# A decoder layer on one core: how batch 0's similarity is summed, in what order its first projections run, who scales the down weights, and batch 1's output projection by tiles

### What is the reference?

```python
# first stage, for each batch
Xn = layernorm(X, gamma, beta)
Q, K, V = split(Xn @ W_in + b_in)
K, V = rotary(K, 128), rotary(V, 128)
A = 0.5 * sum_tokens(K / norm(K) * V / norm(V)) + 0.5      # one gate per feature
x = LN(2 * X + (A * Q) @ W_out + b_out)
# second stage
probs = softmax(clip(where(mask, q @ k.T / 4, -1e4), -50, 50))
delta = clip(residual_scale, 0, 0.3) * (probs @ v @ Wo.T + bo)
x = LN(x + layernorm(delta, ln_gamma, ln_beta))
# third stage
h = silu((x @ gate_w.T) * gate_s) * ((x @ up_w.T) * up_s)
x = LN(x + (h @ down_w.T) * down_s)
```

### What was edited?

Batch 0's similarity is computed as batch 1's was: DVE weights the products of the two token tiles and adds them, and PE sums with a column of ones. The second half of K's feature tile 1 goes ahead of the similarity, V tile 0 goes ahead of y, and K/V projection (1, 1) is parted around the transposes of x1. The residual sum of batch 0 moves behind the z scaling on DVE. The scaling of the down weights moves from DVE (six instructions) to POOL (four of 128x768), ahead of the root of batch 1's LayerNorm; POOL also scales the gain row by the residual scale, once. In batch 1's loop the scores' product order by halves changes, the output projection of batch 0 runs by token tiles, and the LayerNorms behind it too, with a root for each tile. DVE's splitting of q (1, 1) moves to the end of batch 0's loop, and the three steps that turn the heads all stand behind batch 1's step 0. ACT's second piece of down weights moves from step 5 to step 7.

```diff
 # order of the jobs, and PE's own
-        (("a", 0), [7]), (("zt", 1, 0), [5]), (("zt", 1, 1), [6]), (("y", 0), [0]), (("kv", 1, 0), [2]), (("v", 0, 0), [7]), (("v", 0, 1), [4]), (("x1t", 0), [6]), (("kv", 1, 1), [0]),
+        (("a", 0), [7]), (("zt", 1, 0), [5]), (("zt", 1, 1), [6]), (("v", 0, 0), [7]), (("y", 0), [0]), (("kv", 1, 0), [2]), (("v", 0, 1), [4]), (("kv", 1, 1), [0]), (("x1t", 0), [6]),
...
-            first_k(1, [0])
+            first_k(1)
             similarity(0)
             transpose_z(1)
-            first_k(1, [1])
+            pe.wait_ge(loaded["wv"], 16)
+            first_v(0)
             y_proj(0)
             z_transposed(1)
             kv_proj(1, 0)
-            pe.wait_ge(loaded["wv"], 16)
-            first_v(0)
             first_v(1)
+            kv_proj(1, 1, [0])
             transposes(("x1t", 0), x1, x1_ready[0], 2)
-            kv_proj(1, 1)
+            kv_proj(1, 1, [1])
...
             def similarity(b):
                 begin("a", b)
-                pe.wait_ge(prod_ready[b], 2)
-                pe.wait_ge(pair_ready[b], 1)
-                if b > 0:
-                    pe.wait_ge(ones_ready, 1)
-                    pe.wait_ge(prod_summed, 1)
+                pe.wait_ge(ones_ready, 1)
+                pe.wait_ge(prod_summed, b + 1)
                 for c in range(DC):
...
-                    for t in range(TT):
-                        last = nc.tensor.matmul(ps[:, bank("a", b), c:c + 1], kv_prod[:, b, t, P * c:P * (c + 1)],
-                                                pair_inv[:, b, t:t + 1], start=(t == 0), stop=(t == TT - 1))
+                    last = nc.tensor.matmul(ps[:, bank("a", b), c:c + 1], kv_prod[:, b, 0, P * c:P * (c + 1)],
+                                            ones_col[:], start=True, stop=True)
 # DVE, head
             products(0)
-            first_residual(0)
+            weighted_products(0)
             tokens_out(1)
             gate_rows(0)
             z_scale(1)
+            first_residual(0)
             first_residual(1)
 # POOL
+            def scale_down(n):
...
+                run = slice(DOWN_RUN * n, DOWN_RUN * (n + 1))
+                shape = [P, DOWN_RUN, D]
+                link(nc.gpsimd.tensor_tensor(
+                    down_sb[:, run], down_sb[:, run],
+                    col[:, C_US + DOWN_RUN * n:C_US + DOWN_RUN * (n + 1)].unsqueeze(2).to_broadcast(shape), ALU.mult))
+                nc.gpsimd.tensor_tensor(down_sb[:, run], down_sb[:, run],
+                                        row[:, R_DS:R_DS + D].unsqueeze(1).to_broadcast(shape),
+                                        ALU.mult).then_inc(down_scaled, 1)
...
             low(gate_hl, gate_sb[:], gate_low_ready)
+            for n in range(FC // DOWN_RUN):
+                scale_down(n)
+            scale_gain()
             inverse_root(1)
 # PE, a unit of two steps
                 if u + 1 < B * UNITS:
                     scores(*divmod(u + 1, UNITS))
+                if u - UNITS - 1 in range(TT):
+                    out_proj(0, ("delta", 0, u - UNITS - 1), [u - UNITS - 1])
 # DVE, side jobs of the loop
-                    if b == 0 and s == 6:
-                        scale_down(0)
...
                     if b == 0 and s == 15:
-                        scale_down(1)
-                    if b == 1 and s == 4:
                         split_q_high(1, 1)
                         split_q_low(1, 1)
-                    if b == 1 and s == 1:
+                    if b == 1 and s == 0:
                         turn_pv(0, 1)
-                    if b == 1 and s == 2:
                         normalise_heads(0, 1)
+                        turn_heads(0, 1)
                     if b == 1 and s == 3:
-                        turn_heads(0, 1)
+                        cross_moments(0)
+                        cross_centre(0)
                     if b == 1 and s == 5:
-                        delta_moments(0)
+                        cross_sum(0)
+                        second_moments(0)
+                        cross_moments(1)
                     if b == 1 and s == 6:
-                        delta_centre(0)
+                        cross_centre(1)
                     if b == 1 and s == 7:
-                        stream2_sum(0)
+                        cross_sum(1)
                     if b == 1 and s == 8:
-                        stream2_stats(0, 0)
-                    if b == 1 and s == 9:
-                        stream2_stats(0, 1)
-                        stream2_variance(0)
+                        second_moments(1)
 # ACT, side jobs of the loop
                     if b == 1 and s == 5:
                         down_negative(0)
+                    if b == 1 and s == 7:
                         down_weights(1)
```

More of the change, by code:

```diff
@@ L46 @@
 HL_PAIRS = ((0, 0), (0, 1), (1, 0))
+SCORE_PAIRS = ((0, 0), (1, 0), (0, 1))
 C_GAMMA, C_BETA, C_BIN, C_BQ, C_BK, C_GS, C_US, C_RS, C_HALF, C_PART = 0, 2, 4, 6, 8, 10, 16, 22, 23, 25
@@ L74, in side_jobs @@
                 5: [(("q", 1, 0), 4), (("v", 1, 2), 6)], 6: [(("q", 1, 1), 5)]}.get(w, [])
-    return {1: [(("delta", 0), 7)], 6: [(("x2t", 0), 2)]}.get(w, [])
+    return {6: [(("x2t", 0), 2)]}.get(w, [])
 def score_banks(b, s):
@@ L84, in weighed_in @@
 def weighed_in(u):
+    if u in (UNITS - 1, UNITS):
+        return [2 * u - 1, 2 * u, 2 * u + 1] if u < UNITS else [2 * u]
     return [n for n in (2 * u - 1, 2 * u) if n >= 0]
@@ L108, in plan @@
             jobs += scores_of(u + 1)
+        if u - UNITS - 1 in range(TT):
+            jobs += [(("delta", 0, u - UNITS - 1), [7])]
         for n in weighed_in(u):
@@ L147, in decoder_layer @@
         rstd = sb("rstd", [P, B, TT])
-        rstd_rs = sb("rstd_rs", [P, B, TT])
         z = sb("z", [P, B * TT, D])
@@ L240, in decoder_layer @@
         hidden_high_ready, hidden_low_ready = sem("hidden_high_ready"), sem("hidden_low_ready")
-        stats_taken = sem("stats_taken")
+        lg_ready = sem("lg_ready")
         last_stats, last_mean = sem("last_stats"), sem("last_mean")
@@ L351, in low, with scale_gain @@
                 nc.gpsimd.dma_start(hl[1][:], raw, accum_op=ALU.add).then_inc(ready, 16)
+            def scale_down(n):
+                pool.wait_ge(loaded["col"], 16)
+                pool.wait_ge(loaded["down"], 16)
+                pool.wait_ge(loaded["late_row"], 16)
+                run = slice(DOWN_RUN * n, DOWN_RUN * (n + 1))
[6 more added lines that the diff above has]
+                                        ALU.mult).then_inc(down_scaled, 1)
+            def scale_gain():
+                pool.wait_ge(loaded["late_row"], 16)
+                pool.wait_ge(res_ready, 2)
+                nc.gpsimd.tensor_tensor(row[:, R_LG:R_LG + D], row[:, R_LG:R_LG + D],
+                                        res2[:, 0:1].to_broadcast([P, D]), ALU.mult).then_inc(lg_ready, 1)
             def x1_shifted(b):
@@ L377, in _, with inverse_root_of @@
             x1_shifted(1)
-            pool.wait_ge(res_ready, 2)
-            def after_cross(b):
+            def inverse_root_of(b, t):
                 uses[0] += 1
                 pool.wait_ge(var_ready, uses[0])
[L382 to L387, removed]
+                nc.gpsimd.tensor_tensor(rstd[:, b, t:t + 1], var_eps[:, b, t:t + 1], power[:, 0:1],
+                                        ALU.pow).then_inc(rstd_ready, 1)
+            for t in range(TT):
+                for _ in ("cross", "second"):
+                    inverse_root_of(0, t)
             pool.wait_ge(down_negated, FC // DOWN_RUN)
             low(down_hl, down_sb[:], down_low_ready)
-            after_cross(1)
+            inverse_root(1)
             inverse_root(1)
@@ L594, in link @@
                 dve.wait_ge(dve_step, steps[0])
-            roots, root_of = [0], [0] * B
+            roots, root_of, root_of_tile = [0], [0] * B, [0] * TT
             def moments(b, src, scale=1.0):
@@ L730, in split_q_low @@
                 ins.then_inc(q_low_ready, 1)
[L731 to L737, removed]
             def split_bo():
@@ L797, in turn_heads @@
                 if b > 0:
-                    dve.wait_ge(*filled("delta", b - 1))
+                    dve.wait_ge(*filled("delta", b - 1, TT - 1))
                 nc.vector.transpose(ctx_out_t[:, c, :],
@@ L803, in delta_moments, with cross_moments, cross_centre, cross_sum @@
                 moments(b, lambda t: ps[:, bank("delta", b), D * t:D * (t + 1)], scale=res2[:, 1:2])
+            def cross_moments(t):
+                dve.wait_ge(*filled("delta", 0, t))
+                link(nc.vector.bn_stats(stats[:, 0, t, :], ps[:, bank("delta", 0, t), D * t:D * (t + 1)]))
+                link(nc.vector.bn_aggr(mean_var[:, 0, t, :], stats[:, 0, t, :]))
+                nc.vector.tensor_scalar(var_eps[:, 0, t:t + 1], mean_var[:, 0, t, 1:2], res2[:, 1:2], EPS,
+                                        ALU.mult, ALU.add).then_inc(var_ready, 1)
+                roots[0] += 1
+                root_of_tile[t] = roots[0]
```

(108 more changed lines are left out.)

### What does the profiler show before the change?

How to read it: one execution, slowest core, us unless ns; L and a number is a source line. 1 busy time by engine, 2 the same in 40 slices (tenths; PEclk the granted TensorE clock), 3 DMA queues, 4 the chain that set the end, 5 groups by cost and what they waited for, 6 DMA issues and landing times. The chain is left out here.

```text
span 110.7 us, 2264 instructions
## 1 busy us (share of the span) xinstructions
PE 102.3 (92%) x842; PEld 71.0 (64%) x842; DVE 87.6 (79%) x217; ACT 74.7 (67%) x112; POOL 26.1 (24%) x41
## 2 busy tenths in 40 slices
PE   6999999999999999999988998999999999999930
PEld 6846567657656665767535553533789998999820
DVE  0736995898888859889899999979979897637572
ACT  3223988968688978889879979999742352444620
POOL 7204942856252000650000003030111130200000
PEclk9999999999999999999999999999999999999997
DMA  3999999999809900089000000000077000020002
GB/s 81 280 280 334 315 418 402 302 327 232 213 7 201 178 3 6 0 157 174 6 0 0 0 6 0 0 0 6 0 145 142 6 0 0 0 95 0 6 0 95
DMA packets 8058, 12.22 MB, mean 110 GB/s; under 512 B 880, under 2 KB 5360, under 8 KB 8048
## 3 DMA queue, kind: packets, MB, share of 16 engines
q1 hardware_dynamic: 6336, 8.13, 22.4%
q0 software_dynamic: 1280, 3.80, 18.2%
q10 hardware_dynamic: 432, 0.15, 0.5%
HBM read 7.75 MB, written 0.52 MB: 75 GB/s over the span
## 5 line engine op out<-in xcount | busy, mean ns | idle before, releaser
L525 ACT ACTIVATE weights<-ps,mask_bias 128x1024 f32<-128x1024 f32 x32 | 33.9, 1112 | 6.0 <-PE ps L1155 5.4
L840 DVE TENSOR_SCALAR weights<-weights 128x1024 f32<-128x1024 f32 x32 | 21.6, 684 | 3.5 <-ACT weights L525 3.4
L1168 PE MATMUL ps<-weights,v_sb 128*32 128x256 f32 x256 | 17.8, 386 | 0.3 <-DVE weights L840 0.3
L1168 PEld LDWEIGHTS ps<-weights,v_sb 128*32 128x32 f32 x256 | 6.3, 108 | 9.8 <-DVE weights L840 3.9
L331 POOL TENSOR_TENSOR rstd<-var_eps,power 128x2 f32<-128x2 f32 x6 | 5.3, 886 | 24.1 <-DVE var_eps L603 19.5
L1155 PE MATMUL ps<-q_high,k_high 32*128 32x512 f32 x64 | 8.1, 490 | 1.5 <-ACT weights L525 0.9
L486 ACT ACTIVATE hidden_high<-silu 128x512 fp32r<-128x512 f32 x6 | 3.8, 632 | 8.3 <-DVE silu L913 6.0
L565 ACT ACTIVATE silu<-ps,col 128x256 f32<-128x256 f32 (+1 forms) x12 | 5.0, 466 | 5.8 <-PE ps L1020 5.8
L1060 PE MATMUL ps<-w_in_sb,z_t 128*128 128x512 f32 x16 | 7.9, 624 | 0.0
L1155 PEld LDWEIGHTS ps<-q_high,k_high 32*128 32x128 f32 x64 | 3.3, 181 | 7.1 <-issue 6.8
L1020 PE MATMUL ps<-x_high,gate_high 128*128 128x256 f32 x24 | 7.1, 294 | 0.2 <-issue 0.2
(11 more groups left out here) (169 smaller groups left out, 258.2 us busy)
## 6 DMA issues: line engine op xcount, KB each, us to landing
ctx_sb<-ctx_t SPq DMA_DIRECT2D x2, 512.0 KB, 7.3
w_in_sb<-w_in SPq DMA_DIRECT2D x3, 256.0 KB, 3.4
gate_sb<-gate_t SPq DMA_DIRECT2D x1, 768.0 KB, 10.7
down_sb<-down_t SPq DMA_DIRECT2D x1, 768.0 KB, 18.2
gate_low<-gate_sb POOLq DMA_DIRECT2D x1, 768.0 KB, 7.0
down_low<-down_sb POOLq DMA_DIRECT2D x1, 768.0 KB, 5.8
row<-rows SPq DMA_DIRECT2D x1, 640.0 KB, 9.3
up_sb<-up_t SPq DMA_DIRECT2D x1, 640.0 KB, 13.0
```

The lines of the kernel that those rows point to most:

```text
L525: nc.scalar.activation(weights[:, (e - 1) % NE], ps[:, k0:k0 + 2, :].rearrange("p a (h s) -> p (a h) s", h=2), ACT.Exp, scale=SCORE_SCALE, ...
L840: nc.vector.tensor_scalar(w, w, E_HIGH, E_LOW, ALU.min, ALU.max).then_inc(clipped, 1)
L1168: last = nc.tensor.matmul(ps[32 * j:32 * (j + 1), bank("pv", b, c), S * half:S * (half + 1)], v_sb[:, b * KT + kt, (2 * c + half) * HG + j ...
```

### What were the times without the change?

| what | before |
|---|---|
| time, median of 3 runs (lowest to highest) | 112.75 us (112.39 to 114.17) |
| profiled execution: its own time, and its span in the trace | 112.46 us, 110.7 us |
| PE, DVE, ACT, POOL busy over the span | 102.3, 87.6, 74.7, 26.1 us |
| head part, up to the first exponential | 0 to 28.70 us |
| 28.70 to 48.00 us (19.30): PE, DVE, ACT busy | 19.30, 15.87, 17.01 us |
| 48.00 to 60.00 us (12.00): PE, DVE, ACT busy | 11.51, 11.49, 10.21 us |
| 66.00 to 78.00 us (12.00): PE, DVE, ACT busy | 11.03, 10.78, 11.47 us |
| 78.00 to 98.00 us (20.00): PE, DVE, ACT busy | 19.70, 15.77, 8.09 us |
| DVE scaling the down weights, three tiles, at 41.14 and at 57.16 us | 1.27 and 1.26 us |
| down weights: load issued at 11.93 us, lands after | 18.2 us |
| ACT between the exponentials, at 63.47 and 64.20 us (down weights) | 0.84 and 0.84 us |

### What was expected?

PE was to pace the head, batch 0's loop and the feed-forward, ACT batch 1's loop. Gains of 0.4 + 0.68 = 1.1 us, with nothing to 0.5 us charged for POOL, gave 111.8 us, between 110.6 and 114.0.

### Did it help?

New time over old: 1.0482, so slower.

| kernel | median (lowest to highest) | ratio to before, 95% interval |
|---|---|---|
| before | 112.85 us (112.2 to 128.1, 6 runs) | 1 |
| changed | 118.21 us (117.07 to 120.1, 6 runs) | 1.0482 (1.0406 to 1.0557) |

The changed kernel is 4.8% slower. Its profiled execution took 118.32 us with a span of 116.4 us, beside 112.46 and 110.7 before. The ratio leaves out runs that were disturbed, such as the one of 128.1 us.

A forecast was written before the change was run, and what follows sets the result against it.

The forecast's parts named there:

- the price of POOL's work: Down-weight multiplications on POOL, ending near 46.5 us: DVE waits about 1.5 us for batch 1's root, nothing to 0.5 us charged.
- The size of POOL's work: On POOL: about 3.5 ns an element, 2.9 us for 768, four of them 11.5 us, 1.1 us for the gain row.
- The strongest rival: POOL multiplications total 17 us, root 6 us late, clips stop, loop loses 4 to 5 us: 116 us; slower by over 2%: 8%.
- DVE's 2.5 us bring nothing: Batch 0's loop: taking 2.5 us of work from DVE gains nothing, since PE paces the loop.
- Batch 1's loop gains 0.68 us: Batch 1's loop: the projection by tiles lets scores come in time for ACT, so its one 0.68 us pause goes.
- the pause: ACT's one pause of 0.68 us in batch 1's loop, which was to go.
- The head gains 0.4 us: Head: 0.5 us off PE's similarity and 0.28 us of waiting filled; y comes 0.4 us later, so about 0.4 of 0.78 stays.
- the K tile: Head: K's tile ahead of the similarity covers DVE's 0.35 + 0.48 us of weighting.
- The wait at x1's transposes: Head: PE's 0.28 us wait there, which the parted K/V projection can fill.
- The feed-forward is unchanged: Feed-forward, the last regime: paced by PE, with no gain or loss counted in the sum.

### Why was the prediction wrong?

**The main cause.** Moving the scaling of the down weights to POOL costs 5 to 6 us, all of the loss. The kernel before with nothing but that move took 117.83 us (ratio 1.0472), the changed kernel without any scaling 112.48 us (1.0006). While POOL multiplies 128x768 elements in SBUF, in 1.8 to 2.2 us, DVE gets no instruction through in its fast one-input form (the clip: 2586 ns in place of 696), nor one that reads two SBUF operands (1571 ns in place of 480). DVE waits to the end of POOL's instruction, runs one of its own, and meets the next. Four instructions lost 6.6 us together, in the loop whose every step needs a clip. A reduction of one input, which takes 1.21 us for 128x1024 where the clip takes 0.69, took 1.21 us beside POOL as well. With it in place of four clips, and with ACT taking over one split of q, the kernel took 113.3 us in spite of POOL's work. The Trainium skill states this in "SBUF — State Buffer", section "Who interferes with whom": VectorE's second pair of SBUF ports is also GpSimd's only one, it is locked for a whole instruction, and what takes it on VectorE's side are two-port modes, which tensor_scalar (the clip's instruction) can enter, and, against a GpSimd instruction that reads SBUF, two SBUF inputs. By that rule, the traces agree wherever POOL multiplied these long rows. They do not for POOL's power: in the kernel before, two q_low instructions with two SBUF inputs ran from 27.17 to 28.05 us under a power on 128x4 that lasted from 27.09 to 28.13, at their usual 0.48 us each.

```profile
27.17 0.88 DVE L727 SCALAR_TENSOR_TENSOR q_low<-q_sb,col,q_high 128x256 fp32r<-128x256 f32 x2
27.09 1.04 POOL L346 TENSOR_TENSOR norm_inv<-norm_sq,power 128x4 f32<-128x4 f32 x1
```

So a POOL instruction's row in the timeline is not always the time in which it shuts DVE out.

**The clock added to it.** With PE idle for 3.2 us the granted clock behind it was 0.60 for 4.1 us; two groups of products took 4.19 us there and 2.60 before, 1.6 of the 5.3 us that were lost between the first exponential and step 8's. The 3.2 us of waiting are most of the rest.

**The step that failed** is the price of POOL's work: 0 to 0.5 us in the sum, 5 to 6 us measured. The prediction let that work act in one way alone, through POOL's own queue: the multiplications would end at 46.5 us and delay the reciprocal root of batch 1's LayerNorm. They ended at 42.0, the gain row at 42.7, and POOL sat idle 7.63 us before the root. What was paid was DVE's time: four DVE instructions between 33.75 and 42.2 us took 8.7 us in place of 2.1. The prediction had no term for that; it held that taking work off DVE leaves batch 0's loop as it is, and did not ask what POOL's new work does to DVE's clips.

The size of POOL's work was too high as well (2.9 us for 768 elements, measured 1.81 to 2.18). It was scaled from instructions of 128 elements that take every other element of their tiles. The Trainium skill's "GPSIMD Engine Reference", section 3.1, has 4497 ns for 2048 elements in float32, from which one estimates 2.2 ns an element. The trace agrees: 1.65 us beside a reduction on DVE are 2.1 ns, and 1.81 us in the changed kernel 2.4.

The profile before held a hint: beside POOL's cross terms DVE's product of the unrotated halves took 0.74 us at 11.30, where it took 0.42 at 27.97, and a split of q 0.61 us at 26.52, where the one ahead of it took 0.35.

**The strongest rival** named 116 us for a root that comes late, and DVE's clips stopped behind it. The time is 2 us short of the measured one, and the mechanism was not what happened: the clips did stop, but no root was late by POOL's queue.

**DVE's 2.5 us bring nothing:** right. The kernel before without any scaling has a ratio of 1.0013 (0.9987 to 1.0039). Between batches it holds only as long as nothing else is put in their place: with the scaling on DVE and the split of q moved beside it the ratio was 1.0116. That the split is what costs it is read from one trace, where this stage is 0.6 us longer than before, and was not tested by itself.

**Batch 1's loop gains 0.68 us:** a little less, 0.58 in the changed kernel, and 0.54 where both kernels go without scaling. The reason was partly off: the pause did not vanish, smaller ones (0.76 and 0.36 us) stand earlier, but the whole stage is shorter.

**The head gains 0.4 us:** no gain was seen. From K's first product to the first exponential the three kernels with the old head took 16.94, 17.22 and 17.34 us, and the five with the new one 16.94 to 17.92, so a loss is not shown either. PE's 0.44 us saved on the similarity were paid back by a wait for the high part of q, 0.47 to 0.83 us in all five and absent in the three, and in three of them by 0.27 to 0.50 us of waiting for the weighted sum, which the K tile was to cover. The wait at x1's transposes stayed at 0.28 us in four of the five. The wait for q comes in part from the same exclusion, as far as the traces tell: two splits of q that take 0.61 us together with POOL at rest took 0.88 in the old head, where one met POOL's cross terms, and 1.13 in the changed kernel, where both did.

**The feed-forward is unchanged:** it took 0.3 us more, in the changed kernel against before (31.61 and 31.29 us) and again where both go without scaling. The cause is open.

### What carries over to other kernels?

Count a second engine's work by what it shuts out, not by its idle time: 2.5 us of DVE work that cost nothing became 8.1 us of POOL work, and 5 to 6 us of run time. Before you move elementwise work to POOL, list DVE's instructions in the same stretch; where they are in the fast one-input form (0.69 us for 128x1024, where the reduction takes 1.21) or read two SBUF operands, and something waits on each, the stretch is the wrong one, though POOL is idle in it. And when an engine's mean duration rises for one instruction with the same shape, look at what the neighbours did in these microseconds: such a wait has no idle time to be found by.

### What did the runs show of the hardware?

- DVE and POOL took turns, one instruction each, so what a DVE instruction loses does not go by its own length: splits of q of 0.35 us lost 1.2 and 1.6 us, clips of 0.69 us lost 2.2 and 1.6. Where POOL's instructions follow one another, the loss grows with the number of DVE instructions that meet one.
- A small DVE instruction with its input in PSUM was spared: the gate's, on 128x2, took 0.143 us at 38.77, under a POOL instruction that ran from 37.40 to 39.05. It is a single case, and too short to tell for larger ones.
- POOL waits as well: its 128x768 took 1.65 us with a reduction on DVE, and 1.91 and 1.85 us in the same kernel where a DVE instruction of a form that is shut out was still running at its start. The first of the four took 2.14 us though DVE ran only reductions, so that length is not DVE's doing; its cause is open.
